# Moving the stacked pieces of one of four groups from SyncE's queue to GpSimd's, in the first layer's output head

## The chip, the cores and the metric

The kernel runs on one core of one Trainium2 chip. The metric is the device time of one launch in microseconds (us), the median of several runs. Times inside the kernel are read from the profile of one execution on that core; they count from the first instruction.

## The reference, cut to what matters

Two layers run one after the other over eight images of 8 channels and 256 x 256 pixels. The first is a Fourier operator on four channel groups of ten features each, the second a state-space scan. The change touches only the end of the first layer, its two-layer output head, which is applied to every pixel:

```python
for i in range(4):
    h1 = _spectral_conv(h, sp_w1[i], sp_w2[i])
    h2 = _gconv1x1(h, w_w[i], w_b[i])
    h = h1 + h2
    if i < 3:
        h = _gswish(h, betas[i])
h = _gswish(_gconv1x1(h, fc1_w, fc1_b), betas[3])   # 10 -> 128 per group
return _gconv1x1(h, fc2_w, fc2_b)                   # 128 -> 2 per group
```

The input image is then added to this output.

## The kernel before, in words

`fno_stage` handles the first layer, one image after another in a loop over b. An image is folded to two halves, so `h` holds 80 rows (4 groups x 2 halves x 10 features) by 32768 columns. Four layers write `h`, and then the head works on 16 units of `UNIT` = 2048 columns (`NUNIT` = 16), each of four blocks of 512 columns and four groups. Groups are taken in the order `ORDER` = [0, 2, 1, 3]. The engines follow programs of their own, written out by hand, and meet at semaphores:

- VectorE (`split_step`, lines L733 to L739) turns the float32 columns of a unit into three bf16 pieces whose sum is the value. Pieces 0 and 1 go to `pieces_h` (in `wmix`), piece 2 to the part of `h` that the unit before has left (to `z_last` for unit 0). There is one set of pieces 0 and 1. So step 0 of the next unit first waits for `stack_in[g]` of all four groups, which says that the transfers of the present unit have landed. Each step raises `piece_ready`.
- SP moves pieces into `stack[u % 2]` (in `scratch`), where six slots of 20 rows lie under one another, 120 rows in all: piece 0 three times, piece 1 twice, piece 2 once. Each slot of each group is a transfer of 20 rows x 2048 bf16, so a unit has 6 x 4 = 24. The code is `move` (L266 issues). Unit 0 has its own code, `first_stack` (L216): six transfers each for two groups on SP and for two on ScalarE.
- TensorE multiplies: `fc1` (L403) reads a stack and writes a pair of PSUM banks for each block and group; `fc2` (L418) reads ScalarE's result. `fc1` is issued two steps ahead of `fc2`, so the first two `fc1` of a unit stand ahead of the last `fc2` of the unit before.
- ScalarE applies the activation, 128 x 1024 at a time (L530), 16 times per unit.
- VectorE adds bias and the input image to `fc2`'s output (`residual`, L748), block by block. Its program for one turn of the loop is `split_step(u+1, 0)`, `split_step(u+1, 1)`, `residual(u, 0)`, `split_step(u+1, 2)`, `split_step(u+1, 3)`, `residual(u, 1)` to `residual(u, 3)`.
- GpSimd loads the input image in chunks of 1024 columns (L565, four transfers of 4 rows) and stores the result (L575, four transfers). Two buffers `xr` serve all chunks: `load(c + 2)` waits until the transfers of `store(c)` have landed, and `store(c)` waits for the two residuals of its chunk. A unit has two chunks.

In rows, "scratch<-wmix" is a transfer of piece 0 or 1, "scratch<-h" of piece 2, "scratch<-z_last" of piece 2 of unit 0. "PEld" is the load of weights. "SPq", "ACTq" are the queues on which SP and ScalarE issue transfers.

Of the kernel before, what the change touches and what calls it, by code (L numbers as in the profile page):

```python
# [14 lines left out]
G = 4  # L15
# [10 lines left out]
PIX = HALF * H  # L26
BLOCK = 512
# [3 lines left out]
UNIT = 2048  # L31
ZBUF = 4
RCHUNK = 1024
SLOTS = [(0, 0), (0, 1), (0, 2), (1, 0), (1, 1), (2, 0)]
SROW = 2 * WID
# [5 lines left out]
ORDER = [0, 2, 1, 3]  # L41


def fno_stage(nc, ctx_nb, x, x1, grid, ident, gblk, gnsel, dfty, dftx, invy, invx,
# [4 lines left out]
    with ctx:  # L49
# [67 lines left out]
        pieces_h = [wflat[:, 0:UNIT // 2].bitcast(BF16), wflat[:, UNIT // 2:UNIT].bitcast(BF16)]  # L117

        def piece_last(u):

            if isinstance(u, int) and u == 0:
                return z_last[:, :].bitcast(BF16)
            return h[:, bass.ds((u - 1) * UNIT, UNIT // 2)].bitcast(BF16)


        stack = [scratch[:, q * (G * UNIT // 2):(q + 1) * (G * UNIT // 2)].bitcast(BF16).rearrange(
            "p (g f) -> p g f", g=G) for q in range(2)]
# [49 lines left out]
        piece_ready = sem("piece_ready")  # L177
# [3 lines left out]
        z_mm = sem("z_mm")  # L181
# [11 lines left out]
        NUNIT = PIX // UNIT  # L193
# [8 lines left out]
        def stand(eng):  # L202

            eng.sem_inc(carrier, 1)
# [4 lines left out]
        def first_stack(eng, b, g):  # L209

            eng.wait_ge(h_written, START + (b + 1) * HPB)
            stand(eng)
            eng.wait_ge(piece_ready, b * (NUNIT * 4) + 4)
            for slot, (piece, _) in enumerate(SLOTS):
                held = pieces_h[piece] if piece < 2 else piece_last(0)
                eng.dma_start(stack[0][SROW * slot:SROW * (slot + 1), g, :],  # L216
                              held[SROW * g:SROW * (g + 1), :]).then_inc(stack_in[g], 16)

        @block.sync
        def _(sp):  # L220
            for t, src in CONSTS:
                sp.dma_start(full(t), src).then_inc(const_in, 16)

            sp.wait_ge(setup_v, 1)

            sp.dma_start(w1_raw, w1f).then_inc(w1_raw_in, 16)

            sp.wait_ge(setup_v, 9)

            with sp.Fori(0, NB) as b:  # L230
                sp.dma_start(xc[0], x_dense[b]).then_inc(dense_in, 16)

                sp.wait_ge(st_part, 2 * b + 1)
                for c in range(NCHUNK):
                    if c >= 2:
                        sp.wait_ge(fc0_mm, b * NPAIR + (c - 1) * 4)
                    for g in range(G):
                        sp.dma_start(xc[c % 2][QUAD * g:QUAD * g + 4, :],
                                     x_half[b, 4 * g:4 * g + 4, c * CHUNK:(c + 1) * CHUNK]).then_inc(xc_in[c % 2], 16)
                        sp.dma_start(xc[c % 2][QUAD * g + 4:QUAD * g + 8, :],  # L240
                                     grid[:, c * CHUNK:(c + 1) * CHUNK]).then_inc(xc_in[c % 2], 16)
                with sp.Fori(0, NLAYER) as l:
                    n = b * NLAYER + l

                    sp.wait_ge(o_ready, START + 2 * n)
                    stand(sp)
                    sp.wait_ge(z_used, ZBUF + b * (PIX // BLOCK * G))
                    sp.dma_start(wflat, wsp[l]).then_inc(wmix_in, 16)

                sp.wait_ge(o_ready, START + 2 * (b + 1) * NLAYER)  # L250
                sp.dma_start(w2_s.rearrange("p g m -> p (g m)"), w2f).then_inc(w12_in, 16)

                sp.wait_ge(h_written, START + (b + 1) * HPB)

                first_stack(sp, b, ORDER[0])
                first_stack(sp, b, ORDER[2])

                def move(u, piece):

                    held = pieces_h[piece] if piece < 2 else piece_last(u)  # L260
                    slots = [slot for slot, (hp, _) in enumerate(SLOTS) if hp == piece]

                    sp.wait_ge(piece_ready, b * (NUNIT * 4) + (4 * u + [1, 3, 4][piece]))
                    for slot in slots:
                        for g in range(G):
                            sp.dma_start(stack[u % 2][SROW * slot:SROW * (slot + 1), g, :],  # L266
                                         held[SROW * g:SROW * (g + 1), :]).then_inc(stack_in[g], 16)

                for u in range(1, NUNIT):
                    if u >= 2:  # L270
                        sp.wait_ge(z_mm, b * (PIX // BLOCK * G) + (u - 1) * (UNIT // BLOCK * G))
                        stand(sp)
                    for piece in range(3):
                        move(u, piece)

                sp.wait_ge(x1_out, (b + 1) * (NRC * G * 16))
                stand(sp)
            sp.wait_ge(x1_out, NB * NRC * G * 16)
# [217 lines left out]
        @block.scalar  # L496
        def _(act):
            act.sem_inc(h_written, START)
            act.sem_inc(z_act, AHEAD)
            act.wait_ge(const_in, 16 * len(CONSTS))  # L500

            act.wait_ge(setup_v, 3)
            nc.scalar.activation(spt[:, 12:24], spt[:, 0:12], ACT.Exp, scale=-1.0).then_inc(setup_a, 1)
            act.wait_ge(setup_a, 1)
            nc.scalar.activation(spt[:, 12:24], spt[:, 12:24], ACT.Ln, bias=1.0).then_inc(setup_a, 1)

            act.wait_ge(setup_v, 9)
            with act.Fori(0, NB) as b:

                act.wait_ge(st_v, (b + 1) * 3)  # L510
                nc.scalar.activation(gn[:, 2:3], gn[:, 1:2], ACT.Sqrt).then_inc(st_sqrt, 1)
                with act.Fori(0, NPAIR // 8) as kk:
                    for k in range(8):
                        act.wait_ge(fc0_mm, b * NPAIR + kk * 8 + (k + 1))
                        stand(act)
                        nc.scalar.copy(h[0:CH, bass.ds(kk * (16 * BLOCK) + k * 2 * BLOCK, 2 * BLOCK)],
                                       bank(PAIR[k % 3], 2)[0:CH, :]).then_inc(h_written, 1)
                with act.Fori(0, NLAYER - 1) as l:
                    act_layer(act, b * NLAYER + l, l, b * HPB + (l + 1) * NPAIR, False)
                act_layer(act, b * NLAYER + (NLAYER - 1), NLAYER - 1, b * HPB + NLAYER * NPAIR, True)  # L520
                first_stack(act, b, ORDER[1])
                first_stack(act, b, ORDER[3])
                NBLK = PIX // BLOCK
                with act.Fori(0, NBLK // 2) as kk:
                    for i in range(2 * G):
                        g = ORDER[i % G]
                        act.wait_ge(z_mm, b * (NBLK * G) + kk * (2 * G) + i + 1)

                        act.wait_ge(z_used, b * (NBLK * G) + kk * (2 * G) + i + 1)
                        nc.scalar.activation(z[i % ZBUF], bank([0, 4][i % 2], 2), ACT.Silu,  # L530
                                             scale=sp_f[:, g:g + 1], bias=b1sp[:, g:g + 1]).then_inc(z_act, 1)

        @block.gpsimd
        def _(pool):
            with pool.Fori(0, NB) as b:
# [22 lines left out]
                def load(c):  # L558
                    if c >= 2:
                        pool.wait_ge(x1_out, b * (NRC * G * 16) + (c - 1) * G * 16)  # L560
                        stand(pool)
                    for q in range(2):
                        for yh in range(2):
                            lo = QUAD * (2 * q + yh)
                            pool.dma_start(xr[c % 2][lo:lo + 4, :],  # L565
                                           x_half[b, 8 * q + yh:8 * q + 8:2,
                                                  c * RCHUNK:(c + 1) * RCHUNK]).then_inc(xr_in[c % 2], 16)

                def store(c):
                    pool.wait_ge(x1_done, AHEAD + b * (PIX // BLOCK) + (c + 1) * (RCHUNK // BLOCK))  # L570
                    stand(pool)
                    for q in range(2):
                        for yh in range(2):
                            lo = QUAD * (2 * q + yh)
                            pool.dma_start(x1_half[b, 8 * q + yh:8 * q + 8:2, c * RCHUNK:(c + 1) * RCHUNK],  # L575
                                           xr[c % 2][lo:lo + 4, :]).then_inc(x1_out, 16)

                load(0)
                load(1)
                for c in range(NRC):  # L580
                    store(c)
                    if c + 2 < NRC:
                        load(c + 2)

        @block.vector
        def _(v):
# [1212 lines left out]
```

## Time and profile before

| what | value |
|---|---|
| median of 3 runs | 22172.48 us (22171.16 to 22175.89) |
| profiled execution, its own time | 22183.45 us |
| span of that execution's profile | 22181.9 us |
| TensorE matmul busy | 15082.6 us (68%) |
| VectorE busy | 15451.9 us (70%) |
| ScalarE busy | 12729.9 us (57%) |
| GpSimd busy | 14619.7 us (66%) |

The first layer fills about the first 8200 us of the span; the rest is the second layer, which has VectorE and GpSimd busy nearly all the time. The busy shares are therefore means over two very different stages, and the head must be read by itself: in the first image it lasts from 628.53 us, when the first piece is sent, to about 1055 us, and eight such stretches follow one another with the four layers between them.

### The profile page before, as it was taken

The numbers are of one execution on the slowest core, as the hardware profiler recorded it, in microseconds if no ns is written. First come the engines' busy times: TensorE is split into PE (matmuls) and PEld (weight loads), VectorE is DVE, ScalarE is ACT, GpSimd is POOL, SyncE is SP. The second block draws the span as 40 slices with busy tenths as digits, with TensorE's granted clock in tenths as the row PEclk, the third lists the DMA queues.
The fourth block names the chain that finished last, engine by engine and source line by source line (L and its number), as shares of the span: only waits on it lengthen the run. The fifth ranks groups of instructions, "written<-read, shape, count | busy, mean of one in ns | idle before, by whom it ended". The sixth has DMA issues, their size and how long they took to land.

```text
span 22181.9 us, 309219 instructions
## 1 busy us (share of the span) xinstructions
PE 15082.6 (68%) x79038; PEld 5555.7 (25%) x79038; DVE 15451.9 (70%) x13830; ACT 12729.9 (57%) x17547; POOL 14619.7 (66%) x7856
## 2 busy tenths in 40 slices
PE   7787877777777856666666666666666666666666
PEld 5261625344352611111111111111111111111111
DVE  3323333333323238999999999999999999999999
ACT  4656555565646555555555555555555555555555
POOL 0202121121202028999999999999999999999999
PEclk9898988888888976767777776777767677676777
DMA  0303121221203034545555455454545555454554
GB/s 24 72 18 75 27 62 38 50 51 38 63 24 73 19 95 154 164 163 161 164 161 165 161 164 164 161 164 162 164 160 165 163 161 164 161 165 163 162 163 155
DMA packets 838848, 2651.29 MB, mean 120 GB/s; under 512 B 172440, under 2 KB 208544, under 8 KB 828832
## 3 DMA queue, kind: packets, MB, share of 16 engines
q1 hardware_dynamic: 768608, 2591.33, 37.4%
q0 software_dynamic: 65536, 33.78, 0.8%
q14 instruction: 1412, 11.57, 0.2%
q10 hardware_dynamic: 2880, 7.87, 0.2%
q8 instruction: 412, 6.75, 0.1%
HBM read 2296.23 MB, written 50.59 MB: 106 GB/s over the span
## 4 chain that ended last, share of the span: by engine, by line
DVE 23%; issue 21%; POOL 10%; ACT 5%; DVEq 2%; PE 1%; POOLq 0%; ACTq 0%; DMA 0%; SPq 0%
DVE hs L1618 16%; POOL hc L1567 7%; DVE drive L1607 6%; POOL drive L1576 3%; ACT PSM L1364 2%; ACT L1364 1%; POOL dtx L1586 1%; DVEq L1617 1%; PE PSM L1215 1%; PE PSM L1198 0%; ACT L1472 0%; DVEq L1615 0%; DVE ta L1641 0%; ACT L1443 0%; ACT wm L1475 0%
## 5 line engine op out<-in xcount | busy, mean ns | idle before, releaser
L1618 DVE TENSOR_TENSOR_SCAN hs<-PSM,carry,drive 128x512 f32<-128x512 f32 x8208 | 9940.2, 1270 | 582.8 <-ACT PSM L1364 382.3
L1567 POOL TENSOR_TENSOR hc<-hs,cb 128x1024 f32<-128x1024 f32 x4104 | 9582.3, 2365 | 607.8 <-DVE hs L1618 583.9
L1198 PE MATMUL PSM<-hc,ident_m 64*64 64x512 f32 x32808 | 6432.4, 870 | 4724.5 <-POOL hc L1567 4723.2
L1364 ACT ACTIVATE PSM<-dt_,a_neg 128x512 f32<-128x512 f32 x8208 | 5575.7, 688 | 4217.6 <-DVE hs L1618 4107.5
L1576 POOL TENSOR_TENSOR drive<-dtx,bb 128x1024 f32<-128x1024 f32 x1539 | 3640.4, 2365 | 0.0
L1198 PEld LDWEIGHTS PSM<-hc,ident_m 64*64 64x64 f32 x32808 | 1224.0, 171 | 9485.8 <-issue 9478.2
L1607 DVE TENSOR_TENSOR drive<-PSM,bb 128x1024 f32<-128x1024 f32 x2565 | 3090.1, 1207 | 465.1 <-ACT PSM L1376 253.6
L540 POOL COPY scratch<-wcur 96x2560 f32<-96x2560 f32 (+1 forms) x96 | 289.4, 3033 | 3809.6 <-ACT wcur L465 2989.9
L530 ACT ACTIVATE Gs<-PSF,b1sp,sp_f 128x1024 f32<-128x1024 f32 x1536 | 1786.4, 1203 | 1064.3 <-PE PSF L403 1035.9
L403 PE MATMUL PSF<-scratch,w_s 120*128 120x512 bf16 x4096 | 1381.1, 431 | 944.5 <-DMA scratch<-h 670.8
L350 PE MATMUL PSF<-h,scratch 128*80 128x256 f32 x8192 | 1814.6, 385 | 83.4 <-DVE scratch L711 83.4
L350 PEld LDWEIGHTS PSF<-h,scratch 128*80 128x80 f32 x8192 | 1755.1, 215 | 146.2 <-DVE scratch L711 98.8
L453 DVE COPY scratch<-PSF 128x640 f32<-128x640 f32 x512 | 422.3, 825 | 1919.8 <-PE PSF L290 1919.8
L748 DVE SCALAR_TENSOR_TENSOR scratch<-PSF,b_s,scratch 128x512 f32<-128x512 f32 x512 | 384.0, 750 | 1938.0 <-PE PSF L418 1857.7
L565 POOL DMA_DIRECT2D scratch<-in_x_dram x1024 | 533.7, 521 | 1532.5 <-DMA x_dram<-scratch 827.1
L575 POOL DMA_DIRECT2D x_dram<-scratch x1024 | 593.0, 585 | 1409.8 <-DVE scratch L748 1282.0
L418 PE MATMUL PSF<-Gs,wmix 128*32 128x512 f32 x6144 | 1200.8, 650 | 5.3 <-ACT z_last L530 5.3
L493 ACT ACTIVATE h<-PSF,spb,sp_r 80x1024 f32<-80x1024 f32 x768 | 923.0, 1203 | 376.6 <-PE PSF L350 374.6
L403 PEld LDWEIGHTS PSF<-scratch,w_s 120*128 120x128 bf16 x4096 | 262.2, 102 | 2455.1 <-issue 1096.0
L1370 ACT COPY carry<-hs 128x4 f32<-128x4 f32 x2051 | 402.4, 196 | 791.5 <-DVE hs L1618 783.6
L382 PE MATMUL PSF<-scratch,w_s 128*80 128x512 f32 x1024 | 513.3, 665 | 296.2 <-DVE scratch L668 296.2
L290 PE MATMUL PSF<-ident_s,h 80*128 80x80 f32 x8192 | 642.8, 236 | 43.5 <-ACT h L493 33.4
(181 smaller groups left out, 13306.2 us busy)
## 6 DMA issues: line engine op xcount, KB each, us to landing
bb<-bc_dram SPq DMA_DIRECT2D x2052, 512.0 KB, 5.0
cb<-bc_dram SPq DMA_DIRECT2D x2052, 512.0 KB, 4.1
scratch<-wmix SPq DMA_DIRECT2D x2480, 80.0 KB
wmix<-in_wsp_dram SPq DMA_DIRECT2D x32, 1200.0 KB, 6.8
scratch<-h SPq DMA_DIRECT2D x480, 80.0 KB
shuf<-x_dram SPq DMA_DIRECT2D x528, 32.0 KB
u<-shuf SPq DMA_DIRECT2D x260, 64.0 KB, 2.7
bc_dram<-bcs SPq DMA_DIRECT2D x65, 256.0 KB, 4.2
```

The lines of the kernel that those rows point to most:

```text
L290: m = nc.tensor.transpose(bank(PAIR[t % 3] + xh)[:, CH * i:CH * (i + 1)], h[0:CH, x0:x0 + HALF], ident_s[0:CH, 0:CH])
L350: m = nc.tensor.matmul(PS[0:CH, PAIR[k % 3] + (yy // 2) % 2, (yy % 2) * H:(yy % 2 + 1) * H], rowW[:, yy, :], h[:, H * yy:H * (yy + 1)], st ...
L403: m = nc.tensor.matmul(bank([0, 4][i % 2] + yh), w1_s[0:STACK, 2 * g + yh, :], stack[i // (STEPS // 2)][0:STACK, g, blk * BLOCK:(blk + 1) ...
L418: m = nc.tensor.matmul(PS[lo:lo + QUAD, 6 + blk % 2, :], w2_s[:, 2 * ORDER[s % G] + yh, :], z[s % ZBUF][:, yh * BLOCK:(yh + 1) * BLOCK], s ...
L493: nc.scalar.activation(out, bank(PAIR[k % 3], 2)[0:CH, :], ACT.Silu, scale=sp_r[0:CH, bass.ds(l, 1)], bias=spb[0:CH, bass.ds(l, 1)]).then_ ...
L530: nc.scalar.activation(z[i % ZBUF], bank([0, 4][i % 2], 2), ACT.Silu, scale=sp_f[:, g:g + 1], bias=b1sp[:, g:g + 1]).then_inc(z_act, 1)
L1198: m = nc.tensor.matmul(PS[cols, YB + a, :], ident_m[rows, rows], hc[rows, q % 4, dh, :], start=False, stop=False, skip_group_check=True, t ...
L1364: nc.scalar.activation(decay(q, dh), dt_[:, dh, :], ACT.Exp, scale=a_neg[:, q % PAIRS, 2 * (q // PAIRS) + dh:2 * (q // PAIRS) + dh + 1]).t ...
L1567: nc.gpsimd.tensor_tensor(hc[:, q % 4, :, :], hs[:, q % 4, :, :], row_of(cb, q), ALU.mult).then_inc(hc_done, 1)
L1576: nc.gpsimd.tensor_tensor(drive[:, q % 4, :, :], dtx[:, :, :], row_of(bb, q), ALU.mult).then_inc(px_done, 1)
L1607: v.tensor_tensor(drive[:, q % 4, :, :], dtx_p, row_of(bb, q), ALU.mult).then_inc(bx_done, 1)
L1618: v.tensor_tensor_scan(hs[:, q % 4, dh, :], decay(q, dh), drive[:, q % 4, dh, :], carry[:, q, dh:dh + 1], ALU.mult, ALU.add).then_inc(scan ...
```

## The change

The six transfers per unit of group `ORDER[3]` = 3 are taken from SP (units 1 to 15) and from ScalarE (unit 0) and issued by GpSimd, in the same queue as its loads and stores of the image. What is moved, where to and how much of it stays the same. GpSimd's loop becomes one over units: wait until the stack's buffer is free, send the six transfers of unit u as its pieces get ready, then `store(2u-2)`, `load(2u)`, `store(2u-1)`, `load(2u+1)`. SP keeps 18 of 24, in the order 0, 2, 1.

```diff
             eng.wait_ge(piece_ready, b * (NUNIT * 4) + 4)
+            stand(eng)
...
                     for slot in slots:
-                        for g in range(G):
+                        for g in ORDER[0:3]:
                             sp.dma_start(stack[u % 2][SROW * slot:SROW * (slot + 1), g, :],
...
                 first_stack(act, b, ORDER[1])
-                first_stack(act, b, ORDER[3])
...
+                def move(u, piece):
+
+                    held = pieces_h[piece] if piece < 2 else piece_last(u)
+                    g = ORDER[3]
+                    pool.wait_ge(piece_ready, b * (NUNIT * 4) + (4 * u + [1, 3, 4][piece]))
+                    stand(pool)
+                    for slot in [slot for slot, (hp, _) in enumerate(SLOTS) if hp == piece]:
+                        pool.dma_start(stack[u % 2][SROW * slot:SROW * (slot + 1), g, :],
+                                       held[SROW * g:SROW * (g + 1), :]).then_inc(stack_in[g], 16)
+
+                first_stack(pool, b, ORDER[3])
                 load(0)
                 load(1)
-                for c in range(NRC):
+                for u in range(1, NUNIT):
+                    if u >= 2:
+                        pool.wait_ge(z_mm, b * (PIX // BLOCK * G) + (u - 1) * (UNIT // BLOCK * G))
+                        stand(pool)
+                    for piece in range(3):
+                        move(u, piece)
+                    for c in range(2 * u - 2, 2 * u):
+                        store(c)
+                        load(c + 2)
+                for c in range(NRC - 2, NRC):
                     store(c)
-                    if c + 2 < NRC:
-                        load(c + 2)
```

On SP, at unit 1 of an image, the program before has this (the rows between are waits on `piece_ready`):

```order
L266 DMA scratch<-wmix 20x2048 x12
...
L266 DMA scratch<-wmix 20x2048 x8
...
L266 DMA scratch<-h 20x2048 x4
```

The changed program has this in the same place:

```order
L267 DMA scratch<-wmix 20x2048 x9
...
L267 DMA scratch<-wmix 20x2048 x6
...
L267 DMA scratch<-h 20x2048 x3
```

The last piece's first transfer thus stands behind 15 others of its unit, no longer behind 20.

On GpSimd, the program before has this for one chunk in the middle of an image (a store, the wait for its landing, and the load into the freed buffer):

```order
L575 DMA x_dram<-scratch 4x1024 x4
L560 ISA
L565 ISA
L565 DMA scratch<-in_x_dram 4x1024
L565 ISA
L565 DMA scratch<-in_x_dram 4x1024
L565 ISA
L565 DMA scratch<-in_x_dram 4x1024
L565 ISA
L565 DMA scratch<-in_x_dram 4x1024
```

The changed program has six transfers more ahead of every other store (L593 is the wait for the free stack, L582 the waits for pieces):

```order
L593 ISA
L582 REGISTER_ALU
L585 DMA scratch<-wmix 20x2048 x3
L582 REGISTER_ALU
L585 DMA scratch<-wmix 20x2048 x2
L582 REGISTER_ALU
L585 DMA scratch<-h 20x2048
L575 DMA x_dram<-scratch 4x1024 x4
L560 REGISTER_ALU
L565 ISA
L565 DMA scratch<-in_x_dram 4x1024
```

They stand behind the load of the chunk before and ahead of the store of the next one, so the store, its landing and the load behind it move back by what the six take.

## Rows read from the trace of the kernel before

**Rows 1.** Waits, 0 to 8300 us: waiter <- releaser: total, times, longest.

```profile
PE PSF L403 <- DMA scratch<-h: 670.8, 187, 6.7
```

**Rows 2.** Timeline of SP: start, us, operation; first and last piece-2 batch, first image.

```profile
663.93 2.97 SPq L266 DMA_DIRECT2D scratch<-h  x4
...
1024.11 2.97 SPq L266 DMA_DIRECT2D scratch<-h  x4
```

**Rows 3.** Timeline of one unit, 818 to 850 us (in brackets idle time and releaser).

```profile
818.74 2.97 SPq L266 DMA_DIRECT2D scratch<-h  x4
822.86 1.03 PE L403 MATMUL PSF<-scratch,w_s 120*128 120x512 bf16 x2 [5.64 <-DMA scratch<-h]
...
824.44 1.03 PE L403 MATMUL PSF<-scratch,w_s 120*128 120x512 bf16 x2 [0.55 <-DMA scratch<-h]
...
827.43 0.75 DVE L748 SCALAR_TENSOR_TENSOR scratch<-PSF,b_s,scratch 128x512 f32<-128x512 f32 x1 [11.64 <-PE PSF L418]
...
828.63 1.22 DVE L733 CAST wmix<-h 80x2048 bf16 x1 [0.45 <-issue]
...
829.88 15.05 SPq L266 DMA_DIRECT2D scratch<-wmix  x20
...
834.63 2.29 DVE L739 TENSOR_TENSOR h<-h,wmix 80x2048 bf16 x1 [0.26 <-DVE wmix L737]
...
834.89 1.26 PE L403 MATMUL PSF<-scratch,w_s 120*128 120x512 bf16 x4
...
837.25 0.75 DVE L748 SCALAR_TENSOR_TENSOR scratch<-PSF,b_s,scratch 128x512 f32<-128x512 f32 x1 [0.33 <-PE PSF L418]
...
840.07 3.40 ACT L530 ACTIVATE Gs<-PSF,b1sp,sp_f 128x1024 f32<-128x1024 f32 x3
...
845.05 2.97 SPq L266 DMA_DIRECT2D scratch<-h  x4
848.54 2.13 PE L403 MATMUL PSF<-scratch,w_s 120*128 120x512 bf16 x4 [4.51 <-DMA scratch<-h]
```

**Rows 4.** Timeline of GpSimd, 828 to 861 us.

```profile
828.88 2.62 POOL L575 DMA_DIRECT2D x_dram<-scratch  x4 [8.96 <-DVE scratch L748]
834.64 2.28 POOL L565 DMA_DIRECT2D scratch<-in_x_dram  x4 [3.15 <-DMA x_dram<-scratch]
838.69 2.10 POOL L575 DMA_DIRECT2D x_dram<-scratch  x4 [1.76 <-DVE scratch L748]
844.48 2.28 POOL L565 DMA_DIRECT2D scratch<-in_x_dram  x4 [3.69 <-DMA x_dram<-scratch]
856.99 3.09 POOL L575 DMA_DIRECT2D x_dram<-scratch  x4 [10.23 <-issue]
```

**Rows 5.** Timeline of VectorE, 856 to 861 us.

```profile
858.26 1.21 DVE L737 CAST wmix<-h 80x2048 bf16 x1
```

**Rows 6.** Issues by line, whole kernel: duration in ns, min/median/max; first and last start.

```profile
L266 SPq DMA_DIRECT2D scratch<-wmix x2400: 706/706/1814, 646.8 to 8138.3; - x185
...
L238 SPq DMA_DIRECT2D scratch<-in_x_dram x256: 252/253/342, 59.3 to 7251.0; - x128
...
L565 POOL DMA_DIRECT2D scratch<-in_x_dram x1024: 521/521/704, 629.2 to 8154.8; - x171
```

**Rows 7.** DMA queues, 700 to 1020 us: packets, MB, share of 16 engines.

```profile
q1 hardware_dynamic: 9012, 24.63, 33.3%
q0 software_dynamic: 6491, 3.32, 5.5%
```

**Rows 8.** Windows: stretch, its length, busy time by engine, TensorE's clock, DMA share, GB/s.

```profile
829.88:844.90 15.02, 13.21 (x80) 2.38 (x72) 7.96 (x6) 14.26 (x13) 6.18 (x13) 1.00 0.51 114
```

**Rows 9.** Timeline of the first image's head, 628 to 647 us.

```profile
628.53 4.20 SPq L216 DMA_DIRECT2D scratch<-wmix  x5
...
639.31 1.18 SPq L216 DMA_DIRECT2D scratch<-z_last  x1
...
645.53 1.22 DVE L733 CAST wmix<-h 80x2048 bf16 x1 [60.84 <-DMA scratch<-z_last]
```

## The prediction

> **What bounds the head now.** I first read who waits for whom in the first layer. The row to see is TensorE's `fc1` waiting for transfers of piece 2: 670.8 us over 187 waits [rows 1]. The head's compute engines thus stand still at a unit's start, and the last piece ends the wait. Then the timeline of SP gives the length of a unit: piece-2 batches start at 663.93 and, 14 units later, at 1024.11, so a unit takes 360.18 / 14 = 25.73 us [rows 2].
>
> The timeline of one unit shows the circle that sets these 25.7 us [rows 3]. TensorE starts the unit at 822.86. Its second group waits 0.55 us for data and starts at 824.44; `fc2` of the old unit follows, and the residual runs from 827.43 to 828.18. Only then can VectorE go on to the cast of piece 0, 828.63 to 829.85. SP starts at 829.88 and issues 20 transfers in 15.05 us, and from 845.05 the four of piece 2. The first of these lets TensorE start at 848.54. So the circle has three parts: 7.0 us from TensorE's start to SP's (829.88 - 822.86), 15.2 us of issuing (845.05 - 829.88), and 3.5 us from the issue of the first piece-2 transfer to TensorE's start (848.54 - 845.05); together 25.7. SP never waits in the middle: piece 2 is ready at 834.63 + 2.29 = 836.92, long before its turn. The pitch is 15.05 / 20 = 0.75 us, with the gap before the next batch 15.17 / 20 = 0.758; the instruction itself is 0.706 [rows 6].
>
> Everything else has room. ScalarE needs 3.40 / 3 = 1.13 us per activation [rows 3], 16 x 1.13 = 18.1 us a unit, which is the floor of the head. GpSimd does two stores and two loads in 846.76 - 828.88 = 17.88 us, of which 1.76 is a wait for a residual, so its own circle is 16.1 us, the two landings of 3.15 and 3.69 us included [rows 4].
>
> **SP's side of the change.** Five transfers fewer stand ahead of the first one of piece 2 (15 instead of 20): 5 x 0.758 = 3.8 us off the issuing part. The order 0, 2, 1 brings the second group's last transfer one place behind the first's instead of two, and the 0.55 us wait at 824.44 goes. That alone gives 25.7 - 3.8 - 0.55 = 21.4 us. The restart can also get shorter. After the stall two `fc1` matmuls take 1.03 us, and from the first of them to the residual is 827.43 - 822.86 = 4.6 us; in full flow four take 1.26 us and the residual follows 837.25 - 834.89 = 2.4 us behind the first [rows 3]. If the stall nearly vanishes, up to 4.6 - 0.55 - 2.4 = 1.6 us more goes, and SP's circle is 19.8 us. So SP's circle lies between 19.8 and 21.4 us, above ScalarE's 18.1.
>
> **GpSimd's side.** Its circle grows by six transfers of 20 rows, for three waits on pieces and one on the stack I add 0.6 us (an estimate of mine, from gaps of 0.3 to 0.45 us that waits leave elsewhere, such as the 0.45 at 828.63 in rows 3, several of them already passed when reached). The trace has no transfer of this shape on this queue. What it has is 0.521 us for 4 rows of 4 KB [rows 6]. The lower bound is that: 0.52 us. By bytes or rows (80 KB against 16 KB, 20 against 4) the far upper bound is 5 x 0.521 = 2.6 us. Between them stand SP's own rows: 0.706 us for this shape against 0.253 us for one of 4 rows, 2.8 times [rows 6], which for GpSimd would be 1.46 us. Packets point lower. Between 700 and 1020 us the hardware queue shows 9012 packets for 303 transfers of 20 rows, 29.7 each, and the software queue 6491 for 204 transfers of 4 rows, 31.8 each [rows 7]. The small transfer thus already has as many packets as the large one, most of them tiny. If each of the 16 more rows adds a packet, it is 48 against 32, and 0.52 x 48 / 31.8 = 0.79 us. Packets are what a generator of descriptors has to write, so I take this row as the nearest and go to the middle of 0.52 and 0.79: 0.65 us. The circle is then 16.1 + 0.6 + 6 x 0.65 = 20.6 us.
>
> Casts may add to it. A batch of four stores takes 2.10 us at 838.69 but 3.09 us at 856.99 [rows 4], and in it lies a cast from 858.26 to 859.47 [rows 5]; the batch at 828.88, with the cast of 828.63, takes 2.62. A busier GpSimd meets the second cast of a unit more often, at about 1 us (3.09 - 2.10) each time. With half of that, 0.5 us, GpSimd's circle is **21.1 us**, within SP's bounds, and I take it as the new unit. The Trainium skill (SBUF — State Buffer, "SBUF: two separate sides") says that a VectorE cast in its two-port mode locks GpSimd out, which then cannot write descriptors for its own transfers, and that transfers issued from SP or ScalarE are immune. These rows agree. By that rule a full microsecond a unit would be lost, 21.6 us; by the rows without casts, 20.6.
>
> **When does the fourth group arrive?** GpSimd is through with the load behind a unit's last residual at 834.64 + 2.28 = 836.92 [rows 4], which is when piece 2 is ready, too. Six transfers of 0.65 end 3.9 us later, at some 841 on the old unit's scale, and with a landing like SP's 3.5 us they are there at 844.5. SP's first group starts TensorE at 829.88 + 15 x 0.758 + 3.5 = 844.7, and group 3 is wanted only as the fourth. So it costs nothing, and neither does the next cast wait for it, up to some 1.3 us a transfer. The image loads are later by the 3.9 us, but a residual needs its load about half a unit after it was issued.
>
> **Sum.** 15 units per image and 8 images make 120 units: 120 x (25.7 - 21.1) = 552 us. Unit 0: SP needs 640.49 - 628.53 = 12.0 us for 12 transfers while ScalarE issues 12 beside it, and VectorE's first cast waits for them until 645.53 [rows 9]. At 0.758 each it would be 9.1 us. ScalarE keeps six, so I count 2.5 of the 2.9 us, 8 x 2.5 = 20 us (0 to 40). The end of an image has no transfers of pieces, and the second layer is untouched: 0. Total 572 us. The profiled execution would go from 22183.45 to about 21611; the median of the runs is 11 us lower, which gives **21600 us**. A difference under 0.2% (44 us) would not be told from none.
>
> **The rivals.**
> - *The floor is nearer: GpSimd's transfers cost 0.52 and the restart shrinks in full.* Unit 19.8 us: 120 x 5.9 + 20 = 728 us, time 21445. For it: both bounds are real rows. Against: GpSimd's circle is then 16.1 + 0.6 + 3.1 = 19.8 with no cast in the way. Chance 0.22.
> - *GpSimd is clearly the bound, at 0.8 to 1.4 us a transfer.* At 1.1 the circle is 16.1 + 0.6 + 6.6 + 0.5 = 23.8: 120 x 1.9 + 20 = 250 us, time about 21920. For it: SP's ratio of 2.8. Chance 0.17.
> - *GpSimd's long issue makes it slower.* One mechanism: six long issues in the queue of the stores. It decides from (25.7 - 17.2) / 6 = 1.42 us on. At 2.6 the circle is 17.2 + 15.6 = 32.8, 120 x 7.1 = 852 us more, 23025. For it: nothing of this shape was ever issued there. Against: the packet counts. Chance 0.10.
> - *The transfer engines, not the issue, take the time.* If bytes set the pace, a second issuer gains nothing: 22172, within 0.2%. Against: their share is 0.51 while SP issues without pause [rows 8], and the issue takes its least value, 0.706 us, in the median [rows 6]. The Trainium skill (DMA: Bandwidth & Descriptors, "Issuing engines are not separate DMA queues") says that all issuers share the same 16 engines, and that a second one only saves the sequencer's issue time, usually small beside the transfer. Here that issue time is what the circle holds 20 of, so by the rule's own terms it is worth having; by its "usually" the gain would be near none. Chance 0.05.
>
> **How the numbers follow.** My forecast (unit 20.3 to 22.3 us, 21505 to 21745) has 0.43, the rivals 0.22, 0.17, 0.10 and 0.05, and 0.03 is for what I don't see. The range from 21425 to 21850 takes in the forecast, the floor, and GpSimd up to 1.0 us a transfer; above it lie most of the second rival, the third and the fourth. Faster: 0.43 + 0.22 + 0.17 and half of the unseen, 0.83; within 0.2%: 0.05; slower: 0.12.
>
> **What the profile of the changed kernel would show.** SP's batches of 9, 6 and 3 at an unchanged 0.706 us; piece-2 batches 21 us apart. GpSimd's 20-row transfers near 0.65 us, and almost no idle time on GpSimd but for landings. TensorE's wait for pieces down from 670.8 us to under 200. If the period is over 22 us and GpSimd shows no idle, its transfers are dearer than I think; if VectorE's residual waits for the image loads, or `fc1` of group 3 for its stack, GpSimd's queue is late for others. It would be wrong outright if the six transfers took over 1.4 us each, or if SP's landings grew from 3.5 us by as much as was saved.

## The result

The change makes the kernel faster, by a third of what was forecast: 21976.76 us (21959.78 to 21984.54, 4 runs) against 22174.18, a ratio of 0.991 (95% interval 0.9897 to 0.9922), 197 us less where 572 were predicted and outside the range of 21425 to 21850.

The waits of the changed kernel (0 to 8300 us; waiter <- releaser: total, times, longest) answer to [rows 1]:

```profile
PE PSF L404 <- DMA scratch<-h: 556.2, 118, 7.2
```

Fewer waits, 118 for 187, but the total fell by only 115 us, and the longest grew. Its SP timeline, first and last piece-2 batch of the first image, answers to [rows 2]:

```profile
657.24 2.25 SPq L267 DMA_DIRECT2D scratch<-h  x3
...
1001.90 3.27 SPq L267 DMA_DIRECT2D scratch<-h  x3
```

A unit takes (1001.90 - 657.24) / 14 = 24.6 us, 1.1 less than the 25.7 of before. One unit of the changed kernel, from its timelines of TensorE, SP and GpSimd, answers to [rows 3] and [rows 4]; it is one of the longer ones:

```profile
787.10 1.89 PE L404 MATMUL PSF<-scratch,w_s 120*128 120x512 bf16 x4 [4.98 <-DMA scratch<-h]
...
793.40 13.20 SPq L267 DMA_DIRECT2D scratch<-wmix  x15
...
800.82 2.50 POOL L585 DMA_DIRECT2D scratch<-wmix  x5 [0.29 <-PE PSF L404]
803.38 0.50 POOL L585 DMA_DIRECT2D scratch<-h  x1
804.02 2.07 POOL L575 DMA_DIRECT2D x_dram<-scratch  x4
806.71 2.50 SPq L267 DMA_DIRECT2D scratch<-h  x3
813.07 0.50 POOL L565 DMA_DIRECT2D scratch<-in_x_dram  x1 [6.98 <-DMA x_dram<-scratch]
813.20 1.88 PE L404 MATMUL PSF<-scratch,w_s 120*128 120x512 bf16 x4 [6.43 <-DMA scratch<-h]
```

SP's 15 transfers take 13.3 us (806.71 - 793.40), 0.89 each where 0.758 was counted on, and 6.5 us pass from the first transfer of piece 2 to TensorE's start, not 3.5. GpSimd's store is hit as well: 6.98 us until it has landed, where [rows 4] has 3.15 and 3.69. GpSimd's own issue is cheaper than I had thought, and GpSimd still waits for residuals before it stores (last line), so it is not what sets the pace. By line (ns min/median/max), and one row of the waits:

```profile
L585 POOL DMA_DIRECT2D scratch<-wmix x600: 498/498/515, 645.8 to 7952.2; - x150
L267 SPq DMA_DIRECT2D scratch<-wmix x1800: 706/707/2073, 645.2 to 7950.8; - x180
L267 SPq DMA_DIRECT2D scratch<-h x360: 706/723/2262, 657.2 to 7954.7; - x180
...
POOL x_dram L575 <- DVE scratch L766: 318.3, 116, 6.4
```

More than half of SP's issues still take 0.706 us; a sixth take over 0.75, up to 2.3, and these make the mean pitch.

Over all 120 units, from the starts of `fc1` and of SP's batches, the three parts of the circle are, as means in us:

| kernel | TensorE's start to SP's | issuing up to piece 2 | piece 2's issue to TensorE | unit |
|---|---|---|---|---|
| before | 6.8 | 15.5 | 3.7 | 26.0 |
| changed | 6.0 | 12.7 | 5.7 | 24.4 |
| group 3 left out (below) | 5.0 | 11.8 | 3.8 | 20.5 |

120 x (25.96 - 24.41) = 186 us, nearly the whole gain. It includes what unit 0 gives: from SP's first transfer of a head to its first of unit 1 it is 20.7 us before and 18.0 after, in the mean of the eight images. In the first image the first cast starts at 643.91 for 645.53 [rows 9].

### The profile page after: what moved, and what is told of

Its sections match the earlier page's. It is cut to its first block, busy times and chain, and to the rows that moved or that the text cites. A ratio compares the mean times of both kernels' runs of the same rounds, so it can differ in the third digit from the quotient of the medians.

```text
span 21979.6 us, 310075 instructions
## 1 busy us (share of the span) xinstructions
PE 15017.7 (68%) x79038; PEld 5562.7 (25%) x79038; DVE 15447.6 (70%) x13830; ACT 12704.1 (58%) x17547; POOL 14959.4 (68%) x8624
## 4 chain that ended last, share of the span: by engine, by line
DVE 24%; issue 21%; POOL 11%; ACT 5%; DVEq 2%; PE 1%; POOLq 0%; DMA 0%; SPq 0%; ACTq 0%
DVE hs L1636 17%; POOL hc L1585 7%; DVE drive L1625 6%; POOL drive L1594 3%; ACT PSM L1382 1%; ACT L1382 1%; POOL dtx L1604 1%; DVEq L1635 1%; PE PSM L1233 0%; ACT L1490 0%; DVEq L1633 0%; DVE ta L1659 0%; PE PSM L1216 0%; ACT L1461 0%; ACT wm L1493 0%
## 5 line engine op out<-in xcount | busy, mean ns | idle before, releaser
L404 PE MATMUL PSF<-scratch,w_s 120*128 120x512 bf16 x4096 | 1350.5, 428 | 807.7 <-DMA scratch<-h 556.2
```

What stands on the lines that cost most here:

```text
L404: m = nc.tensor.matmul(bank([0, 4][i % 2] + yh), w1_s[0:STACK, 2 * g + yh, :], stack[i // (STEPS // 2)][0:STACK, g, blk * BLOCK:(blk + 1) ...
```

## A measure that leaves the second layer out

The second layer is the same in all kernels, yet it does not always last the same. Its first and last load of the input (L1100 before, shifted by the new lines in others; last two numbers):

```profile
L1100 SPq DMA_DIRECT2D shuf<-x_dram x528: 254/255/421, 8293.8 to 22015.2; - x176
```

```profile
L1118 SPq DMA_DIRECT2D shuf<-x_dram x528: 254/255/677, 8101.1 to 21812.3; - x176
```

Between the two lie 13721 us before and 13711 after. In six kernels below it is 13558 to 13573. So I compare heads by the start of the second layer, here 8294 and 8101, and give the time as well. The ratio behind each time is to the kernel before, run in the same session; its median lay between 22175 and 22198 us.

## What slows the transfers

**Without the six.**

```diff
-                for u in range(1, NUNIT): ... move(u, piece) ...
+                for piece in range(3): move(1, piece)
+                for c in range(NRC): store(c); load(c + 2)
```

(With the waits on `stack_in[3]` taken out for units 2 to 15, and VectorE's first turn peeled off the loop.)

> The changed kernel in which group 3 of units 2 to 15 is not moved at all (its stack keeps unit 0's and unit 1's pieces, so part of the input of fc1 is left out); SP's 18 transfers and their order stay, and GpSimd goes back to stores and loads alone. Read against the changed kernel, where a unit takes 24.4 us: 6.0 from TensorE's start to SP's, 12.7 of issuing 15 transfers (0.85 each), 5.7 from the first piece-2 transfer to TensorE's start. Theory A, the transfers of both queues share a path that is nearly full (engines or ports): without the six, issuing goes back to 15 x 0.758 = 11.4 and the landing to 3.5, a unit is 20 to 21 us, time about 21500 to 21650. Theory B, eighteen transfers on SP are slower for a reason of SP's own (their order 0, 2, 1, or the shorter unit): nothing changes, about 21975.

Measured: 21374.65 us (ratio to before 0.9642, 0.9626 to 0.9658), second layer from 7626.9. SP's 15 transfers go in 11.8 us and the landing is 3.8 again: theory A. TensorE's waits for piece 2, which answer to the 556.2 us above:

```profile
PE PSF L407 <- DMA scratch<-h: 222.6, 127, 3.3
```

The time lies below its window since the second layer of this run is one of the short ones; with 148.7 us added it is 21523. The six transfers, with the waits that hang on them, thus cost 8101 - 7627 = 474 us.

**Narrow.**

```diff
-    pool.dma_start(stack[...][..., g, :], held[..., :])
+    pool.dma_start(stack[...][..., g, 0:128], held[..., 0:128])   # units 2 to 15
```

> The changed kernel in which GpSimd's six transfers of units 2 to 15 keep their 20 rows, their place in the queue and their waits, but move 128 of 2048 columns each (the rest of group 3 stays from unit 0 and 1, so it is left out of the result). Bytes fall to a sixteenth, packets and issues stay. Theory A (bytes on a shared path): as in the run without the six, 21500 to 21650, landing back near 3.5 us. Theory C, the order in GpSimd's queue: the stores to DRAM now stand right ahead of SP's last pieces and hold up their landing, and the load chain is late: as the changed kernel, about 21975, landing 5.7 us. Theory D, the number of packets or of semaphore writes on the software queue: also about 21975.

Measured: 21594.18 us (0.9741, 0.9725 to 0.9757), second layer from 7707.6, unit 21.2 us. Of the 474 us, 8101 - 7708 = 393 hang on the bytes. The remaining 81 are for the issues, the small packets and the changed order on GpSimd together. The time is within 6 us of what the prediction had forecast for the change, but that is in part luck: the forecast's unit of 21.1 us was GpSimd's circle, while here SP's circle makes the 21.2 (5.2 + 11.6 + 4.4 us), with the landing at 4.4 and not 3.5.

**To DRAM.**

```diff
-    pool.dma_start(stack[...][..., g, :], held[...])
+    pool.dma_start(aside[u % 2, slot], held[...])   # aside: in DRAM
```

> The changed kernel in which GpSimd's six transfers of units 2 to 15 read the same rows with the same bytes but write to a place in DRAM and not to the stack (group 3 is left out of the result from unit 2 on). Theory A1, the transfer engines are what is shared: the same engines carry the same bytes, so SP's pitch stays near 0.85 us and its landing near 5.7, time near 21975 (21900 to 22050). Theory A2, the on-chip memory's write side at the stack's rows is what is shared: SP's landing falls towards 3.5 us and the time to 21500 to 21700.

Measured: 21897.18 us (0.9878, 0.9862 to 0.9895), second layer from 8011.8. That is 3 us under A1's window, and the pitch stays as A1 said (issuing 12.8 us) while the landing does not (4.9 us, not 5.7). Writing to the stack's rows rather than to DRAM is worth 89 us of the 393.

**From DRAM to DRAM.**

```diff
-    pool.dma_start(stack[...][..., g, :], held[...])
+    pool.dma_start(aside[u % 2, slot], x.rearrange("b c (s f) -> (b c s) f", f=1024)[0:20, :])
```

> The changed kernel in which GpSimd's six transfers of units 2 to 15 move 20 rows of 4 KB from the input image in DRAM to a place in DRAM (group 3 is left out of the result from unit 2 on). They touch the on-chip memory nowhere. Read by the start of the second layer, which leaves out what differs there: the kernel before 8294 us, the changed one 8101, with the six writing to DRAM 8012, with the six narrow 7708. Theory A1 (the engines that carry the rows are what is shared): still 7950 to 8050. Theory A3 (reading or writing rows of the on-chip memory is what is shared): near the narrow run, 7700 to 7780.

Measured: 21664.32 us (0.9757, 0.9741 to 0.9774), second layer from 7781.6. A1 as I had put it falls: the same bytes away from the on-chip memory cost only 74 us of 393. But each went as sixteen packets of 5 KB, not twenty of 4, so shape and place had changed together. Hence one more, in rows on both sides:

```diff
+    pool.dma_start(aside[u % 2, slot, :, 0:1024], x.rearrange("b c f -> (b c) f")[0:20, 0:1024])
```

> As the run from DRAM to DRAM, but the six transfers take 20 separate rows of 4 KB on both sides, as the true ones do, where the run before had one stretch of 80 KB, which went as sixteen packets of 5 KB. Group 3 is left out of the result from unit 2 on. Start of the second layer: 7782 us in the run before, 8012 with the rows read from the on-chip memory and written to DRAM, 8101 in the changed kernel. Theory A1 (ten engines with two rows each are what is shared, and the run before escaped it by its shape): 7950 to 8050. Theory A3 (reading and writing the on-chip memory's rows is what is shared): 7760 to 7820.

Measured: 21771.44 us (0.981, 0.9794 to 0.9827), second layer from 7855.8, between both windows. So neither theory holds alone. The steps of the ladder are: issues, small packets and order 81 us; carrying 20 rows at all 148 (7856 - 7708); reading them from the on-chip memory and not from DRAM 156 (8012 - 7856); writing them to the stack 89. Together 474.

The parts of the circle show where each step acts (means of all 120 units, in us):

| kernel | TensorE's start to SP's | issuing up to piece 2 | piece 2's issue to TensorE | unit |
|---|---|---|---|---|
| group 3 left out | 5.0 | 11.8 | 3.8 | 20.5 |
| narrow | 5.2 | 11.6 | 4.4 | 21.2 |
| DRAM to DRAM, 16 packets | 5.4 | 11.6 | 4.8 | 21.8 |
| DRAM to DRAM, 20 rows | 5.5 | 11.6 | 5.3 | 22.4 |
| on-chip memory to DRAM | 6.0 | 12.8 | 4.9 | 23.7 |
| changed (on-chip memory to stack) | 6.0 | 12.7 | 5.7 | 24.4 |

SP's issuing gets longer only where GpSimd's full rows are read from the on-chip memory, 12.7 to 12.8 us for 11.6 to 11.8; the landing grows with every step but that one. Why a read from there should hold up SP's issue no run shows.

What the queues have in common can be read from the starts and durations of the packets of 4 KB, 700 to 980 us. Before, at most ten are under way at once for 99% of the time; in the changed kernel, with both queues sending, still for 97%. So the second queue brought no engines that the first did not use. Nor do the packets get slower: 0.276 us in the mean on SP's queue before, 0.270 in the changed kernel. They wait longer for their turn.

**Sixteen rows.**

```diff
-    sp.dma_start(stack[...][SROW * slot:SROW * (slot + 1), g, :], held[SROW * g:SROW * (g + 1), :])
+    sp.dma_start(stack[...][SROW * slot:SROW * slot + 16, g, :], held[SROW * g:SROW * g + 16, :])
```

> The kernel before, in which each of SP's 24 transfers of units 2 to 15 moves 16 of its 20 rows (four rows of each slot are left out). 20 rows give 30 packets on the hardware queue, 20 of data and 10 small ones, which suggests ten engines with two rows each. Theory A1 (ten engines nearly full): 16 rows go to 16 engines with one row each, so the landing falls by 0.3 us and more, and if the issue of 0.706 us was held up by the engines, it falls too, towards 0.35 us: time 21200 to 21900 by how much of the issue falls. Theory E: the issue of 0.706 us is a cost of the queue by itself and of every such shape: issuing stays 15.2 us, time 22050 to 22170.

Measured: 22131.14 us (0.9979, 0.997 to 0.9989), second layer from 8245.4. The issue falls (0.589 us in the median) and the 20 transfers ahead of piece 2 take 13.3 us, but the landing grows to 5.9: from first issue to TensorE's start it is 19.1 us as before, with a fifth less to carry. The time lies in theory E's window, but not for its reason, as issuing did not stay at 15.2 us; theory A1's is missed. The queues of the two kernels, 700 to 980 us (packets, MB, share of 16 engines), before first:

```profile
q1 hardware_dynamic: 7920, 21.64, 33.2%
```

```profile
q1 hardware_dynamic: 8448, 17.32, 42.4%
```

Less data over the same time takes the engines longer: 264 transfers each, 5280 rows before and 4224 with sixteen. 0.332 x 16 x 280 / 5280 = 0.28 us a row before, 0.424 x 16 x 280 / 4224 = 0.45 us now. The packets themselves say the same: with sixteen rows up to sixteen are under way, at 0.436 us each, for ten at 0.276, some 36 rows a microsecond both ways. So more engines at once did not help; what they reach for together did not give more. The Trainium skill (SBUF — State Buffer, "Door 1: The DMA port swizzle") says that neighbouring rows lie in fours behind one memory port, and gives a port some 27.2 GB/s. An estimate by that page: 4 rows x 4096 B / 27.2 GB/s = 0.60 us for one transfer, of sixteen rows or of twenty. The equal 19.1 us agree with it, though the pitches, 0.77 and 0.66 us, lie above it; a port's own load no run here shows.

**Another order.** If only the stack's rows were in the way, neighbours in SP's queue should not write the same ones:

```diff
-    for slot in slots:
-        for g in ORDER[0:3]:
+    for k in range(len(slots)):
+        for j, g in enumerate(ORDER[0:3]):
+            slot = slots[(j + k) % len(slots)]
```

> The changed kernel with SP's 18 transfers of a unit in another order: within a piece, neighbours differ in both slot and group, where before three neighbours in a row wrote the same 20 rows. All is moved, nothing is left out. Theory A2 (the rows' memory ports are what is shared: 16 rows on 16 engines were no faster than 20 on ten, 24 of them took 19.1 us from first issue to TensorE's start both times): pieces 0 and 1 get through faster, so issuing falls from 12.7 towards 11.4 us and the landing from 5.7 towards 4.5, time 21650 to 21850. Theory A1 (the engines' own rate): the order is nothing to them, 21950 to 22000.

Measured: 21990.09 us (0.9909, 0.9893 to 0.9926), second layer from 8113.2, issuing 12.5 us and landing 5.9. The time is in A1's window: in this kernel, neighbours that write the same rows are not what costs.

## A version that beats both

What keeps transfers and compute apart is that pieces are cut only when the last unit's have landed. VectorE can cut unit u+2 during unit u, if piece 0 takes turns between the halves of `wmix` and pieces 1 and 2 lie in the columns of `h` that unit u+1 has left:

```diff
+            if piece == 0:
+                return wpart[u % 2]
...
+            lo = (u - 1) * UNIT + (2 - piece) * (UNIT // 2)
+            return h[:, lo:lo + UNIT // 2].bitcast(BF16)
...
+                for u in range(NUNIT):
+                    for k in range(UNIT // BLOCK):
+                        residual(u, k)
+                        if u + 2 < NUNIT:
+                            split_step(u + 2, k)
```

> The kernel before with all 24 transfers on SP, but VectorE splits unit u+2 during unit u, into buffers of its own for each parity (piece 0 in the two halves of wmix, pieces 1 and 2 in the columns of h that unit u+1 has left), with a landing semaphore for each parity. Nothing is left out. It takes the 6.8 us from TensorE's start to SP's out of the circle: SP may start a unit as soon as TensorE has left the stack. Theory A and the circle of the prediction: a unit is 15.2 to 15.5 us of issuing and 3.7 to 4 of landing, 19.0 to 19.5 us for 26.0, so 120 x 6.7 = 800 us less, 21300 to 21450. If the circle is not what sets the time (the transfers' own rate does, at 24 a unit): little changes, over 22000.

Measured: 21330.89 us (0.9613, 0.9597 to 0.9629), second layer from 7588.1, unit 20.1 us. That the wait for the landing held up the unit is borne out, but that the time lies in the window is in part luck: the unit is above the 19.0 to 19.5 us expected (120 x 5.8 = 700 us less, not 800), and the second layer of this run is 155 us shorter. SP now issues nearly without pause; from its first transfer of a unit to the next unit's it takes 19.5 us for 24. The same with six on GpSimd:

> The same splitting ahead on the changed kernel, with 18 transfers on SP and 6 on GpSimd. Nothing is left out. With 12.7 us of issuing and 5.7 of landing a unit would be 18.4, near ScalarE's floor of 18.1: 21200 to 21300. But GpSimd's six now can run at the unit's start, beside SP's first ones, and no longer just ahead of the last piece; and GpSimd's own circle (16.1 + 6 x 0.5 + waits = about 20) may be what sets the time: then 21400 to 21500, no better than the same with 24 on SP. I hold the second for likelier, since the run without the six showed 20.5 us a unit with 12 less of such work.

Measured: 21478.04 us (0.9675, 0.9659 to 0.9691), second layer from 7758.7: the likelier case. The share for GpSimd, worth 193 us of head before, now costs 171. With the other order and all 24 on SP:

> Splitting ahead, 24 transfers on SP, in the order in which neighbours differ in slot and group. Nothing is left out. Theory A2: the issue stays at 0.706 (alone, SP is slower than the ports), only the landing gains some tenths, so 0 to 60 us less than without the new order; theory A1: the same time as without it.

Measured: **21255.18 us** (0.9577, 0.9561 to 0.9593), second layer from 7514.6, the fastest kernel, and 76 us under its parent. This edit changes two things: which rows neighbours write, and the order of the groups, which is now 0, 2, 1, 3 as TensorE wants them and no longer 0, 1, 2, 3. No run takes them apart. The trace speaks for the rows having a part: SP's packets of 4 KB take 0.278 us in the mean of the eight heads for 0.289 in the parent, and the gain in head is 74 us of which TensorE's waits for piece 2 make 39 (126.7 to 87.9 us). TensorE's waits for pieces in it:

```profile
PE PSF L407 <- DMA scratch<-z_last: 150.8, 16, 14.9
PE PSF L407 <- DMA scratch<-h: 87.9, 77, 4.4
```

The second fell from 670.8 us [rows 1]; what remains is mostly unit 0, which nothing hides. Both together:

> Splitting ahead, 18 transfers on SP in the order in which neighbours differ in slot and group, 6 on GpSimd. Nothing is left out. With 24 on SP the new order took 74 us off; with the six on GpSimd and the old circle it took nothing off. If the engines' share is what is left to win, this stays near the 21478 us of its parent and above the 21255 of 24 on SP (21400 to 21480); if the order frees the six as well, it comes under 21300.

Measured: 21429.33 us (0.9655, 0.9639 to 0.9671), second layer from 7701.2. Its VectorE row shows who pays, and in which queue:

```profile
DVE scratch L772 <- DMA scratch<-in_x_dram: 889.3, 164, 10.7
```

The residual waits 889 us for image loads that stand behind pieces and stores on GpSimd. The same row before:

```profile
DVE scratch L748 <- DMA scratch<-in_x_dram: 69.8, 15, 5.4
```

**Is it the order or the loop?** The kernels that cut ahead also have VectorE's loop written out, so:

```diff
-                with v.Fori(0, NUNIT - 1) as u:
+                for u in range(NUNIT - 1):
```

> The kernel before with VectorE's loop over units written out 15 times instead of looped; every operation, wait and order stays. It asks two things. In the head: nothing should change, unit 25.7 us, second layer starts at 8290 to 8300 us; that would show that the gain of splitting ahead is from the order and not from the loop that is gone. In the second layer, which none of the kernels touches: it lasted 13711 to 13721 us between its first and last image load in the kernels that keep VectorE's loop as it was, and 13559 to 13573 in the four that change it. If the length of VectorE's program is behind that, this one shows 13560 to 13575 and a time near 22030; if not, 22175.

Measured: 21967.33 us (0.9896, 0.988 to 0.9913).

```profile
L1100 SPq DMA_DIRECT2D shuf<-x_dram x528: 254/255/415, 8238.6 to 21804.9; - x176
```

The second layer lasts 13566 us: the short length comes with VectorE's changed program, though no line of that layer differs. And the head gains 55 us, which I had not expected. VectorE's timeline shows a cause: the residual starts at 822.94 and the cast already at 823.61, 0.67 us later, where [rows 3] has 1.20 (827.43 to 828.63), with 0.45 us of "issue" ahead of the cast, at the turn of the loop. It is 1.20 and 0.67 us in every turn of the loop, and the mean unit is 0.50 shorter (25.96 to 25.46). Of that only 0.32 lies between TensorE's start and SP's; issuing is 0.17 longer and the landing 0.36 shorter, which this run does not explain.

```profile
822.94 0.75 DVE L748 SCALAR_TENSOR_TENSOR scratch<-PSF,b_s,scratch 128x512 f32<-128x512 f32 x1 [10.31 <-PE PSF L418]
823.61 1.21 DVE L733 CAST wmix<-h 80x2048 bf16<-80x2048 f32 x1
```

So of the 706 us of head that cutting ahead won, up to some 55 are the loop's, and of the 866 us of time (22196.55 - 21330.89) about 155 more are the second layer's. Writing out one loop gives 224 us (22190.96 - 21967.33), as much as the change under study.

## Why the prediction was wrong

- **The bound and the circle**: right as a description. In every kernel that cuts behind the landing, the unit is the sum of the three parts. But the new unit of 21.1 us was taken from GpSimd's circle, and it is SP's that set the 24.4; GpSimd waited 318 us for residuals meanwhile. TensorE's wait for pieces, forecast under 200 us, is 556.
- **Five transfers off the issuing, 3.8 us**: the count was right, the pitch was not; of 3.8 us, 2.8 were seen (15.5 to 12.7). With the six gone, 3.7.
- **"15 x 0.758 + 3.5" and "so it costs nothing"**: the step that failed. I carried SP's pitch and landing over unchanged, as if GpSimd's six ran beside SP's eighteen for nothing. The pitch became 0.85 us and the landing 5.7. Against the run without the six, issuing lost 1.0 and landing 1.9 us a unit, and TensorE's start to SP's another 1.0 (6.0 for 5.0): 3.9 of the unit's 24.4 us.
- **The rival of the transfer engines, 0.05**: much too low. I took a share of 0.51 [rows 8] for room. But 30 packets for 20 rows [rows 7] are 20 of data and 10 small ones, which reads as ten engines, and 0.51 x 16 = 8.2 of ten are busy; the packets bear the ten out, as shown above. An estimate from them would have told: 24 x 20 rows x 0.276 us / 10 engines = 13.2 us a unit, whoever issues them, and GpSimd's 64 rows of loads and stores at 0.29 us add 1.8 if they share the ten. That is 15.0 us, where the forecast had 11.4 + 3.5 = 14.9 from SP's first issue to TensorE's start, with no slack for either queue. The rule that I set aside (the Trainium skill, DMA: Bandwidth & Descriptors, "Issuing engines are not separate DMA queues") said that transfers from all issuers run on the same engines and interleave. The trace agrees: GpSimd's six slowed SP's eighteen (issuing 12.7 us for 11.8, landing 5.7 for 3.8). "If bytes set the pace, a second issuer gains nothing" was too hard, though: it gained 197 us.
- **GpSimd's price, 0.65 us**: 0.498 measured, below my lower bound of 0.52. Twenty rows cost no more to issue than four. Both rivals with a dear issue fell; the first of them (about 21920 us) lies near the measured time by luck, as GpSimd was not the bound. The ratio of 2.8 from SP's rows compared unlike transfers: the 0.253 us is for four rows of 16 KB from DRAM.
- **The restart**: up to 1.6 us shorter besides the 0.55. Where the stall got short it is seen: 5.0 us in the run without the six, for 6.8; in the changed kernel 6.0, as the stalls stayed.
- **Unit 0, 2.5 us an image**: right in size, 2.7 in the mean (20.7 to 18.0 us).
- **The second layer, 0**: nearly right for the change itself (13721 and 13711), but not to be counted on.

That the six slow the eighteen, and mostly by the bytes they carry, is shown by the runs; that both queues' packets take turns on ten engines is read from the packets. What stays open is why reads and writes of the on-chip memory have a part of the ladder of their own; a run in which GpSimd's 20 rows use other engines, or only write, was not made.

## What to carry to other kernels

A second queue helps with the issue, not with the way. Before a transfer is moved to another issuer, count on how many engines one such transfer runs, and hold the share of busy engines against that number and not against 16; if it is near full, expect the issue and the landing of everything else to grow (here 1.0 and 1.9 us a unit for six transfers of 24). It is worth more to start transfers earlier, by cutting the wait for the last ones' landing out of the circle, than to share them out; and compare stages by their own start and end, since an untouched one can shift by 150 us.

## What was not expected of the hardware

- GpSimd issues a transfer of 20 rows x 4 KB in 0.498 us, SP the same one in 0.706; one of four rows takes GpSimd 0.521 (4 KB a row) and SP 0.253 (16 KB a row, from DRAM).
- Packets of 4 KB took no longer with two queues sending (0.270 us for 0.276), and no more than ten were under way; what grew was the wait ahead of them.
- SP's issuing of 15 transfers took 12.7 to 12.8 us beside full rows that GpSimd read from the on-chip memory, and 11.6 beside rows of the same size read from DRAM.
- Sixteen rows for twenty sped up the issue (0.589 us) and lengthened the time per row from 0.28 to 0.45 us, with no gain to the end.
- The turn of VectorE's loop costs 0.53 us between two instructions (1.20 us from start to start for 0.67), 0.45 of it shown as idle.
- The second layer took 13566 us in place of 13721 when a loop of VectorE in the first layer was written out. The cause was not found.
